# Layer-1 attention as elementwise products on VectorE in place of stacked matmuls

**Profiler page.** One profiled execution on the slowest core, in us unless ns is written; L12 is line 12 of the kernel. 1 busy time (PEld: TensorE's weight loads), 2 busy tenths in 40 slices (PEclk: granted clock), 3 DMA queues, 4 the chain that ended last, 5 costly groups with the idle time before them and its releaser, 6 DMA issues. The chain is left out here.

```text
span 2251.3 us, 48891 instructions
## 1 busy us (share of the span) xinstructions
PE 1538.2 (68%) x15966; PEld 1072.7 (48%) x15967; DVE 1340.0 (60%) x3035; ACT 969.4 (43%) x2015; POOL 638.9 (28%) x606
## 2 busy tenths in 40 slices
PE   5677646777777677775642472588988898688830
PEld 3333323333333333334532342588888898566620
DVE  5445456777677677765751476587777865344421
ACT  3334324555455455552221472365555655344310
POOL 2334300000000000003427202366656658000046
PEclk8878867898889889896555686698888968899975
DMA  5666742224223422310002355544444540311123
GB/s 173 170 182 166 191 123 71 54 54 99 59 54 65 94 54 54 73 40 7 0 24 86 127 205 136 90 78 77 82 74 82 88 74 8 96 45 47 45 60 103
DMA packets 124113, 191.77 MB, mean 85 GB/s; under 512 B 27728, under 2 KB 104272, under 8 KB 111568
## 3 DMA queue, kind: packets, MB, share of 16 engines
q1 hardware_dynamic: 119312, 176.83, 33.2%
q0 software_dynamic: 4096, 8.40, 1.3%
q10 hardware_dynamic: 576, 4.72, 0.5%
HBM read 99.43 MB, written 84.93 MB: 82 GB/s over the span
## 5 line engine op out<-in xcount | busy, mean ns | idle before, releaser
L658 DVE TENSOR_REDUCE NM<-psS 128x1 f32<-128x512 f32 (+3 forms) x1024 | 429.8, 472 | 185.7 <-PE psS L580 178.3
L635 ACT ACTIVATE BIG<-psST 128x512 f32<-128x512 f32 (+1 forms) x768 | 362.1, 523 | 374.4 <-PE psST L604 372.7
L1234 POOL TENSOR_TENSOR HX<-HX 128x512 f16<-128x512 f32 x256 | 301.7, 1182 | 208.2 <-ACT HX L1345 207.7
L571 PE MATMUL psS<-BIG 48*128 48x512 bf16 (+3 forms) x1024 | 164.7, 334 | 208.8 <-DMA BIG<-v_stack 98.6
L1340 ACT ACTIVATE HX<-psST 128x512 f32<-128x512 f32 x256 | 152.9, 597 | 245.6 <-PE psST L1273 244.3
L1389 DVE TENSOR_REDUCE NM<-psS 128x4 f32<-128x512 f32 x256 | 174.6, 684 | 120.7 <-PE psS L1256 119.9
L553 POOL TENSOR_TENSOR BIG<-BIG 128x128 f32<-128x128 f32 x64 | 26.1, 407 | 711.0 <-DVE BIG L676 711.0
L571 PEld LDWEIGHTS psS<-BIG 48*128 48x128 bf16 x1024 | 51.4, 97 | 340.5 <-DVE NM L658 205.2
L1288 PE MATMUL psO<-HX,VG 128*128 128x128 f16 x2048 | 181.8, 240 | 35.5 <-DVE HX L1398 34.5
L615 PE MATMUL psO<-BIG 128*32 128x512 f32 (+3 forms) x2048 | 191.0, 470 | 0.0
L1288 PEld LDWEIGHTS psO<-HX,VG 128*128 128x128 bf16 x2048 | 145.4, 109 | 42.9 <-DVE HX L1398 40.9
(11 more groups left out here) (176 smaller groups left out, 2983.9 us busy)
## 6 DMA issues: line engine op xcount, KB each, us to landing
v_stack<-OT_all SPq DMA_DIRECT2D x16, 1024.0 KB, 4.8
BIG<-v_stack SPq DMA_DIRECT2D x16, 1024.0 KB, 13.2
BIG<-q_stack SPq DMA_DIRECT2D x32, 384.0 KB, 5.9
BIG<-k_stack SPq DMA_DIRECT2D x32, 384.0 KB, 9.2
r_parts<-r SPq DMA_DIRECT2D x24, 512.0 KB, 3.6
BIG<-q_parts SPq DMA_DIRECT2D x192, 64.0 KB
BIG<-k_parts SPq DMA_DIRECT2D x192, 64.0 KB
BIG<-r_parts SPq DMA_DIRECT2D x32, 384.0 KB
```

The lines of the kernel that those rows point to most:

```text
L571: nc.tensor.matmul(psS[:, (2 * u + ab) % 3, c0:c1], QS[r, s, 2 * g + hp, qb * P:(qb + 1) * P], KS[r, s, 2 * g + hp, 0:(qb + 1) * P], start ...
L635: nc.scalar.activation(PR[:, v % PRING, ab, 0:w], psST[:, (2 * v + ab) % 3, 0:w], ACT.Exp)\
L658: ins = nc.vector.tensor_reduce(NM[:, g % 2, n:n + 1], psS[:, (2 * u + ab) % 3, c0:c0 + (qb + 1) * P], AX.X, ALU.max, negate=True)
L1234: nc.gpsimd.tensor_tensor(P21[:, v % RING, :], PR1[:, v % RING, :], P11[:, v % RING, :], ALU.subtract).then_inc(p21_done, 1)
```

**Timings so far.**

- time, median of 3 runs: 2189.89 us (2184.66 to 2216.91)
- profiled execution, span: 2251.3 us
- TensorE matmul busy: 1538.2 us, 68%
- TensorE weight load busy: 1072.7 us, 48%
- VectorE busy: 1340.0 us, 60%
- ScalarE busy: 969.4 us, 43%
- GpSimd busy: 638.9 us, 28%
- DMA: 191.77 MB in 124113 packets
- last adds of layer-1 attention (L1453) start: 1913.0 to 1932.8 us
- granted TensorE clock, 1300 to 1900 us: 0.81

**Task.**

```python
x = x + attn0(xn) + ffn0(xn)          # layer 0: causal attention over 512, and a gated recurrence
xn = layernorm(x)
# layer 1, T = 16, B = 512 positions, H = 16 heads, d = 8
qkv = einsum('tbe,fe->tbf', xn, in_proj_weight) + in_proj_bias
q, k, v = split(qkv, 3); q = q * d ** -0.5
idx = clip(pos[None, :] - pos[:, None], -16, 16) + 16
rel_k, rel_v = rel_k_table[idx], rel_v_table[idx]
scores = einsum('nqd,nkd->nqk', q, k) + einsum('nqd,qkd->nqk', q, rel_k)
probs = softmax(scores)
attn = einsum('nqk,nkd->nqd', probs, v) + einsum('nqk,qkd->nqd', probs, rel_v)
x = x + attn @ out_w.T + out_b + moe(xn)   # moe: top-1 of 8 experts
```

**Change tried.** The output step also projects queries, keys and values, in fp32 with features on partitions and the 512 positions on the free axis, into three SBUF arrays. The split into bf16 parts, the scratch in DRAM and the stacks are gone. Scores: VectorE forms (key + relative key) x query for each pair of the 16 x 16, four queries to an instruction, and TensorE sums the 8 features of each head by a matmul with a 0/1 matrix of 32 columns; the pairs are handled in two halves of 8 queries and 16 cyclic distances, so one instruction's keys may fall in two runs. Maximum and sum over keys are strided reductions on VectorE; the subtraction and the scaling run on GpSimd for the first half and on VectorE for the second. Values: TensorE spreads the probabilities from heads to features (32 rows to 128), VectorE multiplies by (value + relative value), and the output projection sums all 16 keys in PSUM. The result is turned back by transposes and added to X. Loops with registers became unrolled code in these blocks. Buffers are laid over the space of earlier ones.

```diff
-        q1_parts = nc.dram_tensor("q1_parts", [NST, 3, D, NBT * P], BF16, kind="Internal").ap()
-        k1_parts = nc.dram_tensor("k1_parts", [NST, 3, D, NBT * P], BF16, kind="Internal").ap()
-        r1_parts = nc.dram_tensor("r1_parts", [NST, 3, 2, P, NBT * P], BF16, kind="Internal").ap()
...
-        HS, XS, XT = carve([P, 2, 4, D]), carve([P, 2, 4, D]), carve([P, 2, S])
+        QT1, KT1, VT1 = (BIG[:, n, :].rearrange("p (b s) -> p b s", b=B) for n in range(3))
+        XT = sb(pc, "XT", [P, 2, 4, D])
+        WP, bias1 = sb(pc, "WP", [P, 3, D]), sb(pc, "bias1", [P, 4])
...
-                    nc.gpsimd.tensor_copy(b_tiles(HX, b), XS[:, s]).then_inc(xs_copied, 1)
-                two_steps(pool, body)
...
+                def of_xt(n):
+                    pe.wait_ge(xT_sb, n + 1)
+                    if n:
+                        pe.wait_ge(log_sb, n)
                     for t in range(4):
-                        ins = nc.tensor.transpose(psA2[:, t, :], XS[:, s, t, :], ident[:, :])
-                    ins.then_inc(xT_ps, 1)
-                    pe.wait_ge(xT_sb, b + 2)
-                    pe.wait_ge(log_sb, b + 1)
-                    for t in range(4):
-                        ins = nc.tensor.matmul(psR[:, t * NE:(t + 1) * NE], XT[:, s, t * P:(t + 1) * P], rw[:, :],
+                        ins = nc.tensor.matmul(psR[:, t * NE:(t + 1) * NE], XT[:, n % 2, t, :], rw[:, :],
                                                start=True, stop=True)
                     ins.then_inc(r_ps, 1)
+                    for k in range(3):
+                        if n:
+                            pe.wait_ge(qkv_sb, 3 * n - 2 + k)
+                        nc.tensor.matmul(psP3[:, k, :], WP[:, k, :], flat(XT[:, n % 2]), start=True, stop=True)\
+                          .then_inc(qkv_ps, 1)
...
+                    for k, (dst, args) in enumerate(((QT1, dict(bias=bias1[:, 3:4], scale=SCALE)), (KT1, dict(bias=bias1[:, 1:2])),
+                                                     (VT1, dict(bias=bias1[:, 2:3])))):
+                        act.wait_ge(qkv_ps, 3 * n + k + 1)
+                        nc.scalar.activation(dst[:, n, :], psP3[:, k, :], ACT.Identity, **args).then_inc(qkv_sb, 1)
...
+        SC = [OT_all[:, :, :], HX[:, :, :, :].rearrange("p c n d -> p c (n d)")]
+        SW = S // 2
+        PQ0 = sb(pd, "PQ0", [P, 2, 4, SW])
+        PQ1 = QT1[:, 0:HB, :].rearrange("p (r i) s -> p r i s", r=2)
+        spare = BIG[:, 0:2, :].rearrange("p a n -> p (a n)")
+        PV = spare[:, 0:3 * 8 * S].rearrange("p (k g i s) -> p k g i s", k=3, g=2, i=4)
+        YT = spare[:, 3 * 8 * S:4 * 8 * S].rearrange("p (k i s) -> p k i s", k=2, i=4)
...
+        def runs(half, r, c):
+            t0 = half * HB + r
+            n = min(max((B - c - t0 + 1) // 2, 0), 4)
+            return [x for x in ((0, n, t0 + c, c), (n, 4, t0 + 2 * n + c - B, c - B)) if x[0] < x[1]]
+        def keys(t, k0, n):
+            return t[:, k0:k0 + 2 * n - 1:2, :]
...
+                pool.wait_ge(max_ready, 2)
+                for c in range(B):
+                    nc.gpsimd.tensor_tensor(SC[0][:, c], SC[0][:, c], M1[0], ALU.subtract).then_inc(sub_ready, 1)
+                pool.wait_ge(recip_ready, 1)
+                for cc in range(HB):
+                    for c in (cc, cc + HB):
+                        nc.gpsimd.tensor_tensor(SC[0][:, c], SC[0][:, c], M1[0], ALU.mult).then_inc(p_ready, 1)
...
+                def copied(t):
+                    act.wait_ge(pq_used, 4 * t + 4 if t < B else 2 * t + 2 * B + 2)
+                    nc.scalar.copy(SC[t // B][:, t % B, :], psA1[:, t % 4, :]).then_inc(s_copied, 1)
+                def exps(half, n):
+                    c = slice(4 * n, 4 * n + 4)
+                    act.wait_ge(sub_ready, 4 * n + 4 if half == 0 else B + n + 1)
+                    nc.scalar.activation(SC[half][:, c, :], SC[half][:, c, :], ACT.Exp).then_inc(exp_ready, 1)
...
+                for t in range(B):
+                    copied(t)
+                act.wait_ge(scattered, 16 * NTILE)
+                for t in range(B):
+                    copied(B + t)
+                    if 4 <= t < 12 and t % 2 == 0:
+                        exps(0, (t - 4) // 2)
+                for n in range(4):
+                    exps(1, n)
+                for q in range(4):
+                    act.wait_ge(y_sum, HB * (q + 1))
+                    if q >= 2:
+                        act.wait_ge(y_turned, q - 1)
+                    nc.scalar.activation(YT[:, q % 2], psY1[:, :, :], ACT.Identity, bias=bout[:, 0:1]).then_inc(y_out, 1)
...
+                def products(t):
+                    half = t // B
+                    for n in range(2 - half):
+                        for r in range(2):
+                            u = 4 * t + 2 * n + r if half == 0 else 2 * t + 2 * B + r
+                            if u >= 2:
+                                dve.wait_ge(pq_used, u - 1)
+                            if t == B and r == 0:
+                                dve.wait_ge(pq_ready, u)
+                            s = slice(n * SW, (n + 1) * SW) if half == 0 else slice(0, S)
+                            for i0, i1, k0, delta in runs(half, r, t % B):
+                                q0 = half * HB + r + 2 * i0
+                                ins = nc.vector.scalar_tensor_tensor((PQ0, PQ1)[half][:, r, i0:i1, :],
+                                                                     keys(KT1, k0, i1 - i0)[:, :, s],
+                                                                     relk1[:, delta + MAXREL:delta + MAXREL + 1],
+                                                                     keys(QT1, q0, i1 - i0)[:, :, s], ALU.add, ALU.mult)
+                            ins.then_inc(pq_ready, 1)
+                def over_keys(half, n, op, signal):
+                    c = slice(n * S // 2, (n + 1) * S // 2)
+                    nc.vector.tensor_reduce(M1[half][:, c], SC[half][:, :, c].rearrange("p c s -> p s c"), AX.X, op)\
+                      .then_inc(signal, 1)
+                def inverse(half):
+                    dve.wait_ge(sum_ready, 2 * half + 2)
+                    nc.vector.reciprocal(M1[half], M1[half]).then_inc(recip_ready, 1)
+                def added(q):
+                    half, r = q // 2, q % 2
+                    dve.wait_ge(y_turned, q + 1)
+                    x = X[:, half * HB + r:half * HB + HB:2].rearrange("p b n d -> p b (n d)")
+                    nc.vector.tensor_tensor(x, psA1[:, :, :], x, ALU.add).then_inc(x2_done, 1)
+                dve.wait_ge(d_in, 16 * 5)
+                for t in range(B):
+                    products(t)
+                for t in range(B):
+                    products(B + t)
+                    if t == 1:
+                        dve.wait_ge(s_copied, B)
+                        over_keys(0, 0, ALU.max, max_ready)
+                        over_keys(0, 1, ALU.max, max_ready)
+                    if t == 11:
+                        dve.wait_ge(exp_ready, 4)
+                        over_keys(0, 0, ALU.add, sum_ready)
+                        over_keys(0, 1, ALU.add, sum_ready)
+                        inverse(0)
+                dve.wait_ge(relv_ready, 1)
+                dve.wait_ge(pq_used, 6 * B)
+                for k in range(NPV):
+                    q, cc = k // HB, k % HB
+                    for g in range(2):
+                        dve.wait_ge(spread_done, 2 * k + g + 1)
+                        if g == 0 and k >= 3:
+                            dve.wait_ge(y_sum, k - 2)
+                        for i0, i1, k0, delta in runs(q // 2, q % 2, cc + HB * g):
+                            ins = nc.vector.scalar_tensor_tensor(PV[:, k % 3, g, i0:i1, :], keys(VT1, k0, i1 - i0),
+                                                                 relv1[:, delta + MAXREL:delta + MAXREL + 1],
+                                                                 psA1[:, i0:i1, :], ALU.add, ALU.mult)
+                        ins.then_inc(pv_ready, 1)
+                    if k in (1, 2):
+                        dve.wait_ge(s_copied, 2 * B)
+                        over_keys(1, k - 1, ALU.max, max_ready)
+                    if 3 <= k < 7:
+                        c = slice(4 * (k - 3), 4 * (k - 3) + 4)
+                        dve.wait_ge(max_ready, 4)
+                        nc.vector.tensor_tensor(SC[1][:, c, :], SC[1][:, c, :],
+                                                M1[1].unsqueeze(1).to_broadcast([P, 4, S]), ALU.subtract).then_inc(sub_ready, 1)
+                    if k in (8, 9):
+                        dve.wait_ge(exp_ready, 8)
+                        over_keys(1, k - 8, ALU.add, sum_ready)
+                    if k == 9:
+                        inverse(1)
+                    if 10 <= k < 14:
+                        c = slice(4 * (k - 10), 4 * (k - 10) + 4)
+                        dve.wait_ge(recip_ready, 2)
```

(156 more changed lines are left out.)

585 lines of the change are left out of this document (53 added, 532 removed).

**Effect.** Faster: a run takes 5.4% less time than it did.

| | before | after |
|---|---|---|
| time, median | 2188.05 us (2184.66 to 2216.91) | 2076.97 us (2075.33 to 2078.55, 3 of 4 runs) |
| ratio | | 0.946, 95% interval 0.939 to 0.953 |
| span of the profiled execution | 2251.3 us | 2073.6 us |
| TensorE matmul / VectorE busy | 1538.2 / 1340.0 us | 1435.3 / 1264.2 us |
| ScalarE / GpSimd busy | 969.4 / 638.9 us | 639.0 / 391.6 us |

The changed kernel is 5.4% faster, 111 us by the medians. The two profiled spans differ by 178 us: the execution that was profiled before was a long one (first experiment). One of four runs of the changed kernel took 2726.66 us, far from the other three, and is left out as a slow run.

What follows compares the result with a forecast made beforehand. The prediction took no single engine to bound the replaced stretch before. New blocks of 135, 35, 200 and 350 us, summed to about 725 against 910, gave about 180 us less: 2010 us, range 1930 to 2100 us.

Steps and rivals of the forecast that it cites:

- Direction and time: Whole kernel: 2010 us, range 1930 to 2100 us, with chance 0.90 of being faster by over 2%.
- The sum of the new blocks: Output step, routing arithmetic, scores and values together: about 725 us, in place of 910 us.
- What was taken away: Output step, routing with projections, and layer-1 attention before: a stretch of about 910 us, from about 1025 to 1935 us.
- Where the gain would be: Over the replaced stretch: about 180 us less, with scratch traffic, bf16 splitting and GpSimd subtraction gone.
- Output step at the low clock: Output step: three projections per batch, about 0.9 us each, near double at low clock, against a removed GpSimd copy: about 135 us.
- VectorE bounds the scores: Scores: VectorE's products, maximum and sum, and contention take 200 us; TensorE hides there.
- The 18 us for maximum and sum: Scores: 18 us of maximum and sum over keys, added to about 157 us of products.
- The allowance of 25 us for contention with GpSimd: Scores: 25 us because VectorE on two SBUF operands slows while GpSimd works, 1.30 us against 0.69.
- TensorE bounds the values: Values: output projection 233 us and spreads 70 us exceed VectorE's about 150 us; 350 us with turns, extra passes and hand-overs.
- Four row tiles run together: Values: 64 spreads at 1.1 us, 70 us in all, if four row tiles overlap as two do before.
- The way to the other side: Values: TensorE stays at clock 0.50 and row tiles don't overlap, adding over 300 us, about 2330 us; chance of slower 0.04.

Runs made afterwards that it cites:

- first experiment: The kernel before, unchanged, profiled once more: 2167.88 us, span 2166.1 us.

**Why the prediction was right, and what was off in it.**

The main cause of the measured gain is that the block of projections, bf16 splitting and scratch stores is gone. The kernel went from 2188.05 to 2076.97 us. Routing and projection took 175 us in an execution of the kernel before without a stall (235 us in one with a stall), and the routing arithmetic that remains takes 24 us: 151 us less. Its three projections moved into the output step and cost 1 to 2 us there (122 us against 120 and 121). Attention itself did not become faster: 580 us of scores and values (218 + 362) stand against 525 to 576 us of stacked bf16 matmuls in four executions. Against the repeat of the kernel before the balance is -151 + 1 + 55 = -95 us over these blocks, and the spans differ by 2166.1 - 2073.6 = 92.5 us. The timed medians differ by 111 us, since that repeat was one of the shorter executions. These are lengths of blocks in traces; no kernel with only the projection block removed was run, and how the 151 us divide between the projections, the splitting and the stores is not shown. The gain also needs the scatter's new cover: its 80 us of issuing lay under the projections before and lie under the score products now, and with the changed kernel made to wait for it first the time was 2158.28 us, only 1.8% below the kernel before.

- **Direction and time: right.** 2010 us in 1930 to 2100 was forecast, 2077 measured.
- **The sum of the new blocks: right, by luck in part.** About 725 us was forecast (its terms add up to 720), 726 measured. By terms: output step 135, measured 122; routing 35, measured 24; scores 200, measured 218; values 350, measured 362. Two terms were 24 us too long and two 30 us too short, and they cancelled.
- **What was taken away: mis-sized, the step that cost the accuracy.** The prediction subtracted 910 us, the stretch in one profile whose span lay 63 us over the median time. A second profile of the same kernel has 821 us there. So the saving was put at 180 us where 111 were measured. Of the 86 us between the two profiles 60 are a near standstill in the projection block and 27 lie in attention, where the length follows the granted clock (525 us at 0.87, 576 at 0.76).
- **Where the gain would be: loosely argued.** The prediction took the three blocks as one stretch and named scratch traffic, splitting and GpSimd work as saved, without pricing each. The scratch stores and the splitting had a block of their own, and that is the gain; the attention block traded stacked matmuls and their splitting for products and sums at about par or a little worse. That TensorE binds the old attention was read from one late stretch (23.4 of 25 us at a clock of 0.99); over the whole block it was busy 457 of 552 us at 0.82.
- **Output step at the low clock: wrong in mechanism, small in size.** Three 512-column matmuls per batch were charged at nearly double price, 86 us for 48 of them; on top of the 80 us that TensorE was busy there already this would have made some 166 us, so the 135 did not follow from it. In fact they brought the clock with them: in the kernel before, three such matmuls added to this step alone gave 124 us at a granted clock of 0.89, against 120 us at 0.51.
- **VectorE bounds the scores: right, with one term too small.** It is busy 198 of 218 us: 167 in products, 28 in maximum and sum over keys, 3 in the reciprocal. The 18 us for maximum and sum were the term that was too small: the first half's alone took 28.0 us here, and the second half's another 28.5 us among the values. The products were priced at 157 us, and with GpSimd's 32 softmax instructions moved to VectorE they took 156. The allowance of 25 us for contention with GpSimd was of about the right size but only in part in slower products (11 us); the rest was idle time of VectorE behind a held-up GpSimd, 17 us. With the move the scores took 206 us, 12 less, although VectorE did 18 us more.
- **TensorE bounds the values: right for their second half.** With 128 of 256 output-projection matmuls left out (about 120 us of work) only 57.5 us went, 43 of them in the second half. In the first half 14 us went: there the second half's softmax passes on VectorE and the exchange of the one PSUM buffer are nearly as slow, and the granted clock was lower (0.84 against 0.90).
- **Four row tiles run together: right.** Four spreads of 512 fp32 columns take 1.14 us together, forecast 1.1.
- **Hiding the scatter:** the changed kernel hides it in full (waiting for it first costs 82.8 us), but that is no gain over the kernel before, which did not become faster (2196.66 us against a median of 2197.37) with the scatter left out, since the projections covered it.
- **The way to the other side**, clock 0.50 through the values and no overlap of row tiles, did not happen: the clock was 0.94 there.

**What to carry to other kernels.**

Before subtracting a stretch of a profile from a median of timed runs, compare the span with the timed runs: here the span was 63 us too long, and the excess lay in the very blocks to be removed: against a second trace they took 86 us more, and the rest of the kernel took 1344 and 1345 us. Look for the end of a block by the last instructions of each of its loops, not by its most visible event. Ask what lay under the work that is removed: a scatter of 80 us needed a new cover. Extra TensorE work in a step where the granted clock reads 0.5 and another engine is as busy can be nearly free, since it may bring the higher clock (here 124 us at 0.89 against 120 at 0.51); and a GpSimd pass next to an unbroken run of VectorE instructions on SBUF operands can wait for the end of the run.

**What the runs showed of the hardware.**

- One GpSimd instruction of 512 fp32 elements, 1.27 us in the median, took 38.65 us while VectorE ran 27 instructions with two SBUF tensors back to back for 37.7 us. It waited for the run, not for one instruction. In two other runs of the same GpSimd code its longest instruction took 29.6 us. The Trainium skill, "SBUF — State Buffer", section "Who interferes with whom", says that a VectorE instruction with two SBUF inputs contends with a GpSimd instruction that reads SBUF; of VectorE's two-port modes it says that whichever engine issues first holds the shared ports for the whole instruction. The contention agrees with the trace; that VectorE kept the ports through 27 instructions goes beyond that sentence. Later, products of 2048 elements beside GpSimd's scaling took 3.2 us (25.2 us for 8) against 2.35 us alone (the mean with GpSimd's part moved away).
- The scatter's descriptor work on GpSimd was held up little by the same kind of VectorE instruction: 64 indirect stores were issued in 83.4, 89.8 and 91.5 us beside the products, in three executions, and in 79.9 us with VectorE idle. The same section of the Trainium skill says that `tensor_tensor` was not seen to stall DMA, and gives as the inferred reason that it takes only the read side of the shared ports while descriptor generation needs the write side. The products here are another instruction with two SBUF inputs; that they never block the scatter for long agrees. Why it grew by 4 to 12 us beside them is open.
- The granted clock of the old output step, with three matmuls per batch added, went from 0.51 to 0.89 when TensorE's busy time rose from 80 of 120 us at the low clock to 96 of 124 us at the higher one. In the score stage, with TensorE busy 120 of 218 us, it read 0.57; in the values, with 324 of 362 us, 0.94.
- The same program in the same block ran with VectorE busy 4.0 us or 42.7 us of the same 60 us, in two executions. In the stalled one the queue of the scratch stores moved 0.79 MB, in the other 11.40 MB, beside a scatter of 64 stores issued in 81.4 and 86.9 us. What holds it up is open.
